# A graph network kernel on one core: the residual biases of four transformer layers move from matmul rows to a GpSimd add

## Chip, cores and metric

One Trainium2 chip, one core of it. The metric is the device time of one execution in microseconds (us); lower is better. The median of 3 runs of the kernel before is 1367.52 us, lowest 1365.2, highest 1370.31.

## What is computed

Four graph blocks over 625 nodes with 512 features and 10,000 edges, each followed by a layer norm of input plus output. The change concerns block 1, four layers of attention and a perceptron, both with a norm whose scale and offset come from a condition vector of each node:

```python
for i in range(NUM_BLOCKS):                  # 4 layers
    y = _cond_layer_norm(x, cond, s1_w[i], s1_b[i], b1_w[i], b1_b[i])
    y = _sparse_attention(y, src, dst, wq[i], bq[i], ..., wo[i], bo[i])   # ends in out @ wo + bo
    x = x + y
    y = _cond_layer_norm(x, cond, s2_w[i], s2_b[i], b2_w[i], b2_b[i])
    y = jax.nn.relu(y @ m_w1[i] + m_b1[i]) @ m_w2[i] + m_b2[i]
    x = x + y
```

The two biases in question are `bo` and `m_b2`, rows of 512 numbers that are added to every node.

## The kernel before, in words

The 625 nodes are 5 tiles of 125 partitions (NT = 5, TILE = 125). X holds the residual in SBUF as 125 x 5 x 512 f32. Products in the layers are made of three passes in a fast f32 form: each operand is split into a high part (by ScalarE, ACT) and a low part (by VectorE, DVE, L1159 for weights), and high x high, high x low and low x high are summed.

Each engine runs its own list in a fixed order, and semaphores with counts tie them together. PSUM banks are handed out by a written plan (BankPlan), which fixes in which order matmul results may take a bank.

A layer runs so: queries, keys, scores of four heads, values, softmax, transposes and weighting by values; then the output projection "o" together with the norm that follows it (norm (i, 2)); the first perceptron product m1 in four columns of 128 features; the second one, m2, together with the norm of the next layer (norm (i+1, 1)). The m2 of layer 3 has no such norm: it is made in pairs of tiles (rows3_normed with i2 = None), and the end of the block follows.

rows3_normed (L1740) is the list of PE for projection and norm: per node tile, the bias row (bias_row L1506 to L1508: a matmul of 33 x 125 by 33 x 512 in bf16 which adds three bf16 parts of the bias), then 4 chunks x 3 passes (L1522), then the factors of the norm (condition, L1688 and L1689: conditions times weights, two matmuls in bf16) and the transposes of the tile two places back (turn_input, L1697). The chunks of the first tile wait each for one input: for "o" for the head's output, for m2 for the low part of one hidden column (hidden_low, L1345).

mid_norm (L1208) is the list of DVE for the same norm: per tile, add the product to X (mid_add, L1200), statistics (L1171, L1175), scale (mid_scale L1182: X minus mean times factor, into XN), shift (mid_shift L1189: times rstd, plus offset), and the low part of the transposed input (mid_low, L1196), which runs two tiles behind. GpSimd (POOL) computes rstd from the variance in two instructions on 125 x 1 (powers, L566 and L567) for each tile; the shift waits for it (rstd_ready1). The first norm, (0, 1), has no product before it: its statistics are taken of the X that block 0 has left, and its five tiles are written out after mid_norm.

Around it on DVE: below the last layer, raw_rest (L1145) and weight_parts (L1148) prepare the condition weights of the next layer, the first ahead of norm (i, 2), the second behind it. After norm (i+1, 1) the first thing on DVE is the low part of wk (weight_low, L1159), for which PE waits before it makes the first keys (arrived("wk"), then L1497). In layer 3 head_weights (L1244, L1245) stands between the hidden low parts.

SyncE (SP) issues the DMAs in a fixed order and waits where a buffer is not free. At the start of the layers: wk, wv, the value bias row, then, when X is complete (x1_ready), X is stored to memory as x1_d in two parts (node_transfer L428, semaphore x1_stored), to be read again at the end of the block. DVE waits for x1_stored before norm (0, 2) (L1336 and L1337), where X is first changed. In each layer SP then loads, each behind a wait for PE: wo, m1, m2, the row of value biases, the condition weights, wq, wk, wv.

The wait and the order in mid_norm before:

```python
                if i == 0:
                    dve.wait_ge(sig("x1_stored"), 32)
                mid_norm(i, 2, "o", i)
```

Of the kernel before, what the change touches and what calls it, by code (L numbers as in the profile page):

```python
# [5 lines left out]
TILE = 125  # L6
# [7 lines left out]
HID2 = 64  # L14
# [3 lines left out]
BIASES = 3 + 2 * LAYERS  # L18
# [94 lines left out]
def build(nc, x, src_t, dst_t, attr_a, attr_b, noise, cols_d,  # L113
          w_qkv, w_o0, w_up0, w_down0, rows0, bias_rows, bias_pick,
# [11 lines left out]
    with ExitStack() as ctx:  # L126
# [54 lines left out]
        BPICK = at(R_ROWS + D + D // 2, (BIASES * TILE + 1) // 2, p=BROWS).bitcast(bf16)[:, 0:BIASES * TILE].rearrange("p (b n) -> p b n", n=TILE)  # L181

# [238 lines left out]
        def _(sp):  # L421
# [66 lines left out]

            def load_raw(layer):
                load(RAW, cond_w[layer, :, :], "raw")  # L490
# [18 lines left out]
            load_row(0)  # L509
            sp.wait_ge(sig("x1_ready"), NT)  # L510
            node_transfer(rows_view(x1_d), X, "x1_stored")

            for i in range(LAYERS):
                B.wait_filled(sp, ("k", i, 3))
# [18 lines left out]
                if i < LAYERS - 1:  # L533
                    load_weight("wq", i + 1)
                else:
                    load(WS3, feat_view(ws3), "ws3")
                B.wait_filled(sp, ("m1", i, FT - 1))
# [12 lines left out]
        def _(pool):  # L550
# [73 lines left out]
            powers(front, pool_chain, 2 * NT)  # L624
            for n in range(2 * LAYERS):
                powers((sig("var_ready1"), sig("rstd_ready1")), pool_chain, n * NT)
            B.wait_filled(pool, ("m1", LAYERS - 1, FT - 1))
# [255 lines left out]
        def _(dve):  # L883
# [324 lines left out]
            def mid_norm(i, n, name, layer):  # L1208

                for t in range(NT):  # L1210
                    mid_add((name, layer, t), (t,))
                    if t == 0:
                        mid_pads(n)
                    mid_stats(t)
                    mid_var(i, n, t)
                    if t in (2, 3):
                        mid_low(i, n, t - 2)
                    mid_scale(i, n, t)
                    if t == NT - 1:
                        mid_low(i, n, t - 2)  # L1220
                    mid_shift(i, n, t)
# [28 lines left out]
            for i in range(LAYERS):  # L1250
# [85 lines left out]
                if i == 0:  # L1336
                    dve.wait_ge(sig("x1_stored"), 32)  # L1337
# [41 lines left out]
            for n, pair in enumerate(PAIRS):  # L1379
                tiles = slice(pair[0], pair[-1] + 1)  # L1380
                mid_add(("m2", LAYERS - 1, n), pair)
# [78 lines left out]
        def _(pe):  # L1460
# [252 lines left out]
            for i in range(LAYERS):  # L1713
# [94 lines left out]
                rows3_normed("o", "wo", OH, OL, out_of_psum(B, "av", i), 2 + 2 * i, i, 2)  # L1808
# [5 lines left out]
                rows3_normed("m2", "m2", HH, HL, lambda f: pe.wait_ge(sig("hidden_low"), FT * i + (f + 1)), 3 + 2 * i,  # L1814
# [165 lines left out]
```

## Time and profile before

| | |
|---|---|
| median of 3 runs | 1367.52 us (1365.2 to 1370.31) |
| profiled execution | 1366.98 us, span in the profile 1365.2 us |
| busy, share of the span | PE 85%, weight load 65%, DVE 64%, ACT 33%, POOL 19% |
| mean granted clock of PE | 0.924 of full speed |
| block 1 (four layers) | about 547 to 1175 us of the span |
| one layer | 155 us |
| bias rows (L1508) | 50 matmuls, 40 of them in the layers; median 426 ns each by the profile |
| POOL in the layers | 40 times two instructions on 125 x 1, no other |

The profile is one execution; its times are counted from the span's start. Matmuls overlap, so their cost is read from the distance between starts, not from the duration. The note in brackets at the end of a timeline line is the idle time of that engine just before and what ended it. "DMA share" in a table of windows is the mean busy share of the 16 DMA engines, "PEclk" the granted clock of PE (1.0 is 2.4 GHz, 0.5 is 1.2 GHz).

### The profile page before, as it was taken

The numbers are of one execution on the slowest core, as the hardware profiler recorded it, in microseconds if no ns is written. First come the engines' busy times: TensorE is split into PE (matmuls) and PEld (weight loads), VectorE is DVE, ScalarE is ACT, GpSimd is POOL, SyncE is SP. The second block draws the span as 40 slices with busy tenths as digits, with TensorE's granted clock in tenths as the row PEclk, the third lists the DMA queues.
The fourth block names the chain that finished last, engine by engine and source line by source line (L and its number), as shares of the span: only waits on it lengthen the run. The fifth ranks groups of instructions, "written<-read, shape, count | busy, mean of one in ns | idle before, by whom it ended". The sixth has DMA issues, their size and how long they took to land.

```text
span 1365.2 us, 15096 instructions
## 1 busy us (share of the span) xinstructions
PE 1162.6 (85%) x5730; PEld 885.8 (65%) x5730; DVE 868.6 (64%) x1536; ACT 456.5 (33%) x673; POOL 265.5 (19%) x313
## 2 busy tenths in 40 slices
PE   5987733668779998799999999999999999879983
PEld 2644511334458986698789877798779877636552
DVE  6676743456545266667766567767766567946885
ACT  1110640000013452246234353245234442215781
POOL 1147438888501001100110001100100001110001
PEclk9988876879889999799999999999999999778897
DMA  6236886312030231211110201112010220100001
GB/s 180 65 90 185 262 282 150 67 34 50 4 124 1 86 99 53 85 62 63 31 41 22 100 24 54 41 62 63 14 49 32 100 62 32 38 0 1 1 1 38
DMA packets 47904, 93.97 MB, mean 69 GB/s; under 512 B 17200, under 2 KB 17600, under 8 KB 46418
## 3 DMA queue, kind: packets, MB, share of 16 engines
q1 hardware_dynamic: 27338, 71.77, 16.5%
q0 software_dynamic: 20480, 20.99, 6.7%
q8 instruction: 62, 1.02, 0.3%
q14 instruction: 24, 0.20, 0.0%
HBM read 74.65 MB, written 17.91 MB: 68 GB/s over the span
## 4 chain that ended last, share of the span: by engine, by line
PE 64%; DVE 13%; POOL 9%; ACT 5%; issue 5%; DMA 3%; SPq 0%; POOLq 0%; DVEq 0%; ACTq 0%
PE ps L1522 15%; PE ps L1469 14%; PE ps L1497 10%; POOL logit_ring L588 6%; PE ps L1502 5%; PE ps L1656 4%; PE ps L1556 4%; POOL arena L582 3%; PE ps L1602 2%; DMA logits_scratch<-arena 2%; PE ps L1627 2%; PE ps L1485 2%; ACT arena L782 1%; PE ps L1508 1%; DVE arena L1421 1%
## 5 line engine op out<-in xcount | busy, mean ns | idle before, releaser
L1469 PE MATMUL ps<-arena 125*128 125x314 f32 (+5 forms) x820 | 225.3, 453 | 15.9 <-DVE neg_max L1028 11.8
L1469 PEld LDWEIGHTS ps<-arena 125*128 125x128 f32 (+5 forms) x820 | 142.1, 186 | 88.6 <-DVE neg_max L1028 17.0
L566 POOL TENSOR_TENSOR var_eps<-mean_var,ln_consts 125x1 f32<-125x1 f32 x70 | 15.6, 223 | 930.6 <-DVE mean_var L1175 565.2
L1627 PE MATMUL ps<-arena 125*125 125x512 f32 x192 | 122.7, 733 | 73.9 <-DVE arena L1057 58.2
L582 POOL DMA_INDIRECT arena<-value_scratch,src_idx x80 | 99.9, 1248 | 75.9 <-issue 33.2
L588 POOL DMA_INDIRECT logit_ring<-logits_scratch,pair_idx x80 | 106.1, 1326 | 24.4 <-issue 24.1
L1556 PE MATMUL ps<-ident,arena 125*125 125x125 f32 x625 | 81.1, 284 | 15.6 <-ACT arena L858 7.7
L1556 PEld LDWEIGHTS ps<-ident,arena 125*125 125x125 f32 x625 | 75.9, 195 | 25.1 <-ACT arena L858 8.9
L1627 PEld LDWEIGHTS ps<-arena 125*125 125x125 f32 x192 | 33.5, 219 | 76.2 <-issue 76.0
L1628 PEld LDWEIGHTS ps<-arena 125*125 125x125 f32 x192 | 41.0, 213 | 56.8 <-issue 56.8
L1497 PE MATMUL ps<-input_high,weight_high 128*128 128x314 f32 x320 | 72.9, 309 | 2.7 <-DVE weight_low L1159 2.7
L782 ACT ACTIVATE arena<-arena,neg_max 125x628 f32<-125x628 f32 x80 | 64.7, 811 | 23.2 <-DVE neg_max L1279 23.2
L1497 PE MATMUL ps<-input_high,weight_low 128*128 128x314 f32 x320 | 72.3, 307 | 0.0
L1159 DVE TENSOR_TENSOR weight_low<-arena,weight_high 128x2048 fp32r<-128x2048 f32 x24 | 54.9, 2286 | 23.3 <-ACT weight_high L753 23.3
L692 ACT ACTIVATE arena<-edge_logits 125x32 f32<-125x32 f32 x20 | 4.6, 229 | 185.5 <-DVE edge_logits L1052 185.5
L763 ACT ACTIVATE input_high<-ps 128x500 fp32r<-128x500 f32 x40 | 23.6, 590 | 119.0 <-PE ps L1697 119.0
L1279 DVE CUSTOM_DVE_ANT_0 arena<-ps,arena 125x628 f32<-125x628 f32 x80 | 60.8, 807 | 3.5 <-PE ps L1469 2.9
L1049 DVE TENSOR_SCALAR arena<-iota_row,dst_f 125x628 f32<-125x628 f16 x80 | 41.5, 580 | 27.7 <-PE ps L1593 27.5
L789 ACT ACTIVATE arena<-ps 125x625 f32<-125x625 f32 x48 | 33.2, 692 | 71.3 <-PE ps L1556 71.3
L1497 PEld LDWEIGHTS ps<-input_high,weight_high 128*128 128x128 f32 x320 | 53.5, 189 | 3.5 <-DVE weight_low L1159 3.5
L753 ACT ACTIVATE weight_high<-arena 128x2048 fp32r<-128x2048 f32 x24 | 45.7, 1905 | 25.6 <-DMA arena<-in_wk 25.6
L1057 DVE TENSOR_TENSOR arena<-arena 125x512 f32<-125x512 f32 x80 | 50.1, 687 | 5.9 <-ACT arena L692 5.9
(267 smaller groups left out, 2618.3 us busy)
## 6 DMA issues: line engine op xcount, KB each, us to landing
logits_scratch<-arena SPq DMA_DIRECT2D x5, 2187.5 KB
arena<-in_m_w SPq DMA_DIRECT2D x8, 1024.0 KB, 6.4
arena<-in_w_up SPq DMA_DIRECT2D x4, 1024.0 KB, 5.5
arena<-in_w_down SPq DMA_DIRECT2D x4, 1024.0 KB, 7.5
arena<-in_wq SPq DMA_DIRECT2D x4, 1024.0 KB, 5.3
arena<-in_wk SPq DMA_DIRECT2D x4, 1024.0 KB, 5.2
arena<-in_wv SPq DMA_DIRECT2D x4, 1024.0 KB, 5.1
arena<-in_wo SPq DMA_DIRECT2D x4, 1024.0 KB, 5.3
```

Of the source, the lines that this page charges most:

```text
L582: g.indirect_dma_start(VG[slot][:, u, :], None, v0_d, bass.IndirectOffsetOnAxis(ap=src_i[:, c:c + 1], axis=0)).then_inc(sig(landed[0]), 16)
L588: g.indirect_dma_start(lg_ring[:, group % 4, u * H0:(u + 1) * H0], None, logits_d, bass.IndirectOffsetOnAxis(ap=pair_i[:, c:c + 1], axis=0 ...
L782: a.activation(P[:, h % 2, t, :], P[:, h % 2, t, :], ACT.Exp, scale=-1.0, bias=negm[:, h % 2, t:t + 1], accum_out=psums[:, h % 2, t:t + 1] ...
L1159: v.tensor_tensor(WLOW[n][:, :, :], WEIGHT[n], WHIGH[n][:, :, :].bitcast(f32), ALU.subtract).then_inc(sig(name + "_low"), 1)
L1279: B.release(("s", i, h, t), v.tensor_tensor_reduce(out=halves(P[:, h % 2, t, :]), in0=B.halves(("s", i, h, t)), in1=halves(LC[:, t, :]), s ...
L1469: last = mm(out_view[:, place:place + HALF_W], w, r[:, lo:lo + HALF_W], start=n == 0, stop=n == len(pairs) - 1 and not open_end)
L1497: mm(r.view(key, 128)[:, place:place + HALF_W], w[:, c, part], x_high[:, c, lo:lo + HALF_W], start=c == 0 and w is high, stop=False)
L1502: last = mm(r.view(key, 128)[:, place:place + HALF_W], high[:, c, part], x_low[:, c, lo:lo + HALF_W], start=False, stop=c == FT - 1)
L1522: last = mm(r.view(key)[:, 512 * b:512 * b + 512], x_part[:, c, tile], w_part[:, c, :], start=bias is None and c == 0 and m == 0, stop=c = ...
L1556: last = nc.tensor.transpose(r.view(key)[:, 128 * t:128 * t + TILE], tile(t), ident[0:TILE, 0:TILE])
L1627: mm(ps[0:TILE, 512 * j:512 * j + 512], onehot, VG[slot][:, u, :], start=False, stop=True, skip_group_check=True)
L1656: last = mm(A.view(("down", pair_n))[:, 512 * b:512 * b + 512], x_part[:, c, tile], w_part[:, c, :], start=False, stop=f == FF0 - 1 and m ...
```

## The change

The biases `bo` and `m_b2` leave the table of bias rows, which shrinks from 11 to 3 entries, and go as rows of their own (residual_rows, 8 x 512). SP loads one row at a time, broadcast to 125 partitions, into a new buffer RESIDUAL_ROW: row 0 ahead of the store of X, each further row when GpSimd has added the one before. GpSimd adds it to all of X in one instruction, after its powers for a norm and after DVE has taken the last scale of that norm from X (scaled1), which is before the product of the next projection is added. DVE waits for that add before the first mid_add of a norm. The wait for x1_stored moves from DVE to GpSimd, ahead of the loop. PE's rows3_normed is called without a bias.

```diff
-BIASES = 3 + 2 * LAYERS
+BIASES = 3
...
+        RESIDUAL_ROW = at(R_ROWS + D + D // 2 + (BIASES * TILE + 1) // 2, 1, D, p=TILE)
...
+            def load_residual_row(n):
+                load(RESIDUAL_ROW[:, 0, :], residual_rows[n, :].partition_broadcast(TILE), "residual_row")
...
             load_row(0)
+            load_residual_row(0)
             sp.wait_ge(sig("x1_ready"), NT)
             node_transfer(rows_view(x1_d), X, "x1_stored")
 
             for i in range(LAYERS):
+                sp.wait_ge(sig("residual_biased"), 2 * i + 1)
+                load_residual_row(2 * i + 1)
                 B.wait_filled(sp, ("k", i, 3))
...
+                if i < LAYERS - 1:
+                    sp.wait_ge(sig("residual_biased"), 2 * i + 2)
+                    load_residual_row(2 * i + 2)
                 B.wait_filled(sp, ("m1", i, FT - 1))
...
+            pool.wait_ge(sig("x1_stored"), 32)
             for n in range(2 * LAYERS):
                 powers((sig("var_ready1"), sig("rstd_ready1")), pool_chain, n * NT)
+                pool.wait_ge(sig("scaled1"), NT * (n + 1))
+                pool.wait_ge(sig("ld_residual_row"), 16 * (n + 1))
+                g.tensor_tensor(X, X, RESIDUAL_ROW.to_broadcast([TILE, NT, D]), ALU.add).then_inc(sig("residual_biased"), 1)
...
                 for t in range(NT):
+                    if t == 0:
+                        dve.wait_ge(sig("residual_biased"), 2 * i + n - 1)
                     mid_add((name, layer, t), (t,))
...
-                if i == 0:
-                    dve.wait_ge(sig("x1_stored"), 32)
                 mid_norm(i, 2, "o", i)
...
                 tiles = slice(pair[0], pair[-1] + 1)
+                dve.wait_ge(sig("residual_biased"), 2 * LAYERS)
                 mid_add(("m2", LAYERS - 1, n), pair)
...
-                rows3_normed("o", "wo", OH, OL, out_of_psum(B, "av", i), 2 + 2 * i, i, 2)
+                rows3_normed("o", "wo", OH, OL, out_of_psum(B, "av", i), None, i, 2)
...
-                rows3_normed("m2", "m2", HH, HL, lambda f: pe.wait_ge(sig("hidden_low"), FT * i + (f + 1)), 3 + 2 * i,
+                rows3_normed("m2", "m2", HH, HL, lambda f: pe.wait_ge(sig("hidden_low"), FT * i + (f + 1)), None,
                              i + 1 if i < LAYERS - 1 else None, 1)
...
-    bias_rows = np.stack([L0["bo"], L0["b2"], *np.stack([L1["bo"], L1["m_b2"]], axis=1).reshape(2 * LAYERS, D),
-                          np.concatenate([L2["b1"], np.zeros(D - HID2, np.float32)])])
+    bias_rows = np.stack([L0["bo"], L0["b2"], np.concatenate([L2["b1"], np.zeros(D - HID2, np.float32)])])
+    residual_rows = np.stack([L1["bo"], L1["m_b2"]], axis=1).reshape(2 * LAYERS, D)
```

## Rows read from the trace of the kernel before

**Rows 1.** Page, part 4: the chain that ended last, by engine.

```profile
PE 64%; DVE 13%; POOL 9%; ACT 5%; issue 5%; DMA 3%; SPq 0%; POOLq 0%; DVEq 0%; ACTq 0%
```

**Rows 2.** Timeline, norm (0, 2): start, duration, engine, line, operation, out<-in.

```profile
661.08 0.38 PE L1689 MATMUL ps<-cond_weight_parts,cond_parts 100*125 100x512 bf16 x1
661.38 0.43 PE L1508 MATMUL ps<-arena 33*125 33x512 bf16 x1
661.74 0.50 PE L1522 MATMUL ps<-weight_high,attended_high 128*125 128x512 f32 x1
...
662.52 0.68 DVE L1200 TENSOR_TENSOR arena<-arena,ps 125x512 f32<-125x512 f32 x1
...
669.24 0.68 DVE L1200 TENSOR_TENSOR arena<-arena,ps 125x512 f32<-125x512 f32 x1
...
672.85 0.69 DVE L1200 TENSOR_TENSOR arena<-arena,ps 125x512 f32<-125x512 f32 x1
...
677.04 0.69 DVE L1200 TENSOR_TENSOR arena<-arena,ps 125x512 f32<-125x512 f32 x1 [0.56 <-PE ps L1522]
```

**Rows 3.** Timeline, norm (1, 1), with the product m2 of layer 0.

```profile
696.16 0.81 DVE L1345 TENSOR_TENSOR hidden_low<-arena,hidden_high 128x628 fp32r<-128x628 f32 x1 [0.48 <-ACT hidden_high L824]
...
697.10 0.42 PE L1522 MATMUL ps<-weight_high,hidden_high 128*125 128x512 f32 x1
...
698.02 0.69 DVE L1200 TENSOR_TENSOR arena<-arena,ps 125x512 f32<-125x512 f32 x1 [1.05 <-PE ps L1522]
...
713.98 0.69 DVE L1200 TENSOR_TENSOR arena<-arena,ps 125x512 f32<-125x512 f32 x1 [0.57 <-PE ps L1522]
```

**Rows 4.** Timeline, end of block 1: the first add of the last m2.

```profile
1172.63 1.20 DVE L1200 TENSOR_TENSOR arena<-arena,ps 125x1024 f32<-125x1024 f32 x1
```

**Rows 5.** Timeline of norm (0, 1); two windows (length, engines busy, PEclk, DMA share, GB/s).

```profile
546.91 0.86 SPq L428 DMA_DIRECT2D block_input_scratch<-arena  x2
...
548.92 0.55 POOL L567 TENSOR_TENSOR rstd<-var_eps,ln_consts 125x1 f32<-125x1 f32 x1
...
550.74 0.74 DVE L1189 SCALAR_TENSOR_TENSOR arena<-arena,rstd,ps 125x512 f32<-125x512 f32 x1
...
547.00:548.00 1.00, 0.71 (x2) 0.51 (x3) 0.88 (x5) 0.52 (x1) 0.00 (x0) 0.50 1.03 399
...
554.75:555.00 0.25, 0.25 (x3) 0.04 (x1) 0.00 (x0) 0.20 (x1) 0.25 (x1) 0.50 0.03 8
```

**Rows 6.** Timeline around the only long GpSimd instruction in block 1.

```profile
1158.21 0.69 DVE L1244 TENSOR_TENSOR arena<-arena 128x512 f32<-128x512 f32 x1
1158.93 0.69 DVE L1245 TENSOR_REDUCE arena<-arena 128x8 f32<-128x512 f32 x1
...
1159.28 1.01 POOL L628 COPY arena<-ident 16x1000 f32<-16x1000 f32 x1 [15.12 <-PE ps L1502]
1159.66 1.18 DVE L1244 TENSOR_TENSOR arena<-arena 128x512 f32<-128x512 f32 x1
```

**Rows 7.** Timeline, end of norm (1, 1) and start of layer 1.

```profile
715.96 0.55 POOL L567 TENSOR_TENSOR rstd<-var_eps,ln_consts 125x1 f32<-125x1 f32 x1
...
719.66 2.28 DVE L1159 TENSOR_TENSOR weight_low<-arena,weight_high 128x2048 fp32r<-128x2048 f32 x1
...
721.99 0.56 PE L1497 MATMUL ps<-input_high,weight_high 128*128 128x314 f32 x2 [0.92 <-DVE weight_low L1159]
```

**Rows 8.** Timeline, DVE behind norm (0, 1) and behind norm (0, 2).

```profile
564.57 2.28 DVE L1159 TENSOR_TENSOR weight_low<-arena,weight_high 128x2048 fp32r<-128x2048 f32 x1
...
682.72 2.34 DVE L1148 SCALAR_TENSOR_TENSOR cond_weight_parts<-arena,cols 100x2048 bf16<-100x2048 bf16 x1
```

**Rows 9.** Windows (PE, PEld, DVE, ACT, POOL busy; PEclk, DMA share, GB/s).

```profile
542.00:543.00 1.00, 0.21 (x1) 0.00 (x0) 0.85 (x3) 0.00 (x0) 0.78 (x2) 1.00 0.00 0
544.00:545.00 1.00, 0.00 (x0) 0.00 (x0) 0.83 (x2) 0.00 (x0) 0.22 (x1) 0.69 0.79 283
564.00:565.00 1.00, 1.00 (x6) 1.00 (x6) 1.00 (x3) 0.00 (x0) 0.00 (x0) 0.57 0.00 0
```

More of the change, by code:

```diff
@@ L113, in build @@
 def build(nc, x, src_t, dst_t, attr_a, attr_b, noise, cols_d,
-          w_qkv, w_o0, w_up0, w_down0, rows0, bias_rows, bias_pick,
+          w_qkv, w_o0, w_up0, w_down0, rows0, bias_rows, bias_pick, residual_rows,
           f_w1, f_w2, cond_w, wq, wk, wv, wo, m_w1, m_w2, rows1,
@@ L1961 @@
         w_qkv=L0["Wqkv"], w_o0=L0["Wo"], w_up0=L0["W1"], w_down0=L0["W2"],
-        rows0=L0["bqkv"][2 * D:], bias_rows=bias_rows, bias_pick=bias_pick,
+        rows0=L0["bqkv"][2 * D:], bias_rows=bias_rows, bias_pick=bias_pick, residual_rows=residual_rows,
         f_w1=L1["f_w1"], f_w2=f_w2, cond_w=cond_w,
```

## The prediction

> **What bounds the kernel now.** I read the chain of work that ended last, then the timeline around each place that the diff touches. The matrix engine (PE) carries 64% of the chain [rows 1], so its bias rows may be worth something; but whether each one sits on the chain has to be read norm by norm, because inside a norm PE, DVE and GpSimd pass every node tile around.
>
> **The bias rows that go.** 40 of the 50 matmuls of L1508 are the layers': five before each output and second perceptron projection. Their price is read from starts, because matmuls overlap: the second factor matmul starts at 661.08, the bias row 0.30 later, the first weight matmul 0.36 after that [rows 2]. Without the bias the weight matmul takes its place and still has to follow a bf16 matmul, so I keep the 0.36 and take 0.30 us for each; ends: nothing (hidden) and 0.66 (both gaps gone).
>
> What of it reaches the chain:
> - Norm after attention, layers 0 to 2. DVE begins it late, at 662.52, straight from its work on the condition weights (L1145), which the change leaves where it is; PE's first sum has been ready for over a microsecond. The add for tile 3 starts 3.61 us after that for tile 2, with no idle time; the one for tile 4 comes 4.19 later, of which 0.56 is a wait for PE [rows 2]. PE gives 1.5 us, but DVE can only use the 0.56: 3 x 0.56 = 1.7 us.
> - The same norm in layer 3 has no such work ahead (the code does it only below the last layer). From the first add to the last DVE needs 3.5 + 3.4 + 3.6 + 3.6 = 14.1 us (a tile with a low part takes the 3.61, one without some 0.2 less), PE the 15.96 of [rows 3], as its work per tile is the same, and 14.8 afterwards. PE stays last: 5 x 0.30 = 1.5 us.
> - Norm after the perceptron, layers 0 to 2. In tile 0 the fourth chunk waits for the last hidden low part, done at 696.97; its matmul starts at 697.10, so only 0.1 us can be gained there. From the first add (698.02) to the last (713.98) are 15.96 us; 1.2 less is 14.8, still above the 14.1 of DVE. So 0.1 + 4 x 0.30 = 1.3 us, three times 3.9 [rows 3].
> - Last perceptron: when its sums are added (1172.63), DVE comes straight from other work, with no idle time [rows 4]. Five bias rows go from PE, DVE starts no sooner: 0.
>
> Gain: 1.7 + 1.5 + 3.9 = **7.1 us**. The shorter bias table at the front takes perhaps a microsecond from DVE, while PE runs its projections without a gap; 0.
>
> **The wait for the stored block input.** X must not be changed before its copy is in memory. This wait stood on DVE before the second norm, where the store was long done. Now it stands on GpSimd ahead of the variance powers of the first norm, and queued behind it are all powers of that norm; DVE's shift waits for these. The two stores are issued at 546.91, and the DMA engines are busy until 554.75 [rows 5]. Ahead of them in the queue comes one new load, the first residual row (125 x 2 KB = 256 KB); at 399 GB/s that is 0.65 us. So GpSimd is released at about 555.7 (0.3 for the completion). The first power then took 0.19 + 0.07 + 0.55, so rstd is there at 556.6, where the first shift started at 550.74 [rows 5]. After it every tile's shift, transposes and factors follow one another as before: **+6.0 us**, undiminished. Ends: 5.0 (no completion time, no added load) and 7.5.
>
> PE sits at 1.2 GHz in this stretch. It fell there while idle, and came back near the end of the slice 564 to 565, about 2 us after PE had restarted [rows 9]. It comes back at some other point of a work stream that is 6 us later: 0.5 us added, between nothing and 1.7.
>
> **The GpSimd add.** Eight times, GpSimd adds a row to X (125 x 2560, f32, two SBUF inputs) after the last scale of a norm. No row shows a long GpSimd add. The nearest is its copy, 1000 elements of one input in 1.01 us [rows 6]: 2.6 us for 2560 if the second input were free, 5.2 us if it costs as much as the first. I take 5.2, as the copy is limited by moving elements, not by arithmetic; the far ends are 2.6 and 10.3 (twice that again). Read alone it is cheap: the next norm's first add (698.02) comes 18 us after the add can start in a norm after attention, and some 100 us after in one after the perceptron. SP waits for it too before it loads the next row: after the attention norm that wait ends near 685, and what is queued behind it, the wk load, has to wait for PE's last perceptron column anyway, 10 us later. After the perceptron norm the loads queued behind are over 30 us away. The row loads move 2 MB over 600 us: 0. The extra wait of DVE before each norm is met long before: 0.
>
> What is not free is the port to SBUF. In layer 3 the DVE product of two SBUF inputs takes 0.69 us; the one that fell on the GpSimd copy (1159.28 to 1160.29) started at 1159.66 and took 1.18, that is 0.49 lost out of an overlap of 0.63 [rows 6]. So DVE work with two SBUF inputs all but stands still under a GpSimd instruction. The Trainium skill (SBUF — State Buffer, "Who interferes with whom") has it as a lock: of two such instructions the second to issue blocks until the first is done. By the row 78% of an overlap is lost, by the rule all of it; over 2.1 us they differ by 0.5.
>
> Which DVE work falls into it:
> - Norm after the perceptron, layers 1 to 3. The last scale is over and the last power ends at 716.51, so the add runs from 716.6 to 721.8. DVE's remaining shift and low parts read PSUM and one SBUF input and should pass. But the low part of wk (two SBUF inputs, 2.28 us) starts at 719.66, and PE has already stood idle 0.92 us for it when it goes on at 721.99 [rows 7]. It now starts at 721.8: **+2.1 us**, three times 6.3.
> - Layer 0: the add runs from 566.5 to 571.7 in the shifted time. The low part of wk, at 564.57 before [rows 8], is due at 570.6 and ends at 574.0; PE would want it at 573.5. +0.5.
> - Norm after attention: the add holds 679.7 to 684.9; the weight parts at 682.72 [rows 8] move back to 684.9 and end at 687.2. The first hidden low part slips by 1.5 us, the next is due 3.5 us later and is on time, and the weight parts are needed only by the factors of tile 0, 10 us on. 0.
>
> PE then stands idle for 3.0 us in each of the three norms. Its clock fell once about 2 us into an idle stretch: PE stopped at 542.2, and the slice 544 to 545 has 0.69 [rows 9]. I let it fall in half of the three, and lose 1.1 us each time (the 2.1 us at half rate seen after the restart): +1.6; ends 0 and 5.
>
> **Sum** against the profiled execution's own 1366.98 us: -7.1 + 6.0 + 0.5 + 6.3 + 0.5 + 1.6 = +7.8, that is 1374.8. The median of the runs shown is 0.5 above the profiled one, so **1375.3 us**.
>
> The Trainium skill (GPSIMD Engine Reference, "Performance versus the Vector engine") times a GpSimd add of 2048 f32 elements at 4497 ns. An estimate from it is 5.6 us for 2560, which would add 0.4 in each of four norms, 1.7 in all, to give 1377.
>
> **Rivals.**
> 1. *The port lets both through* (or the add takes under 3.0 us, the point from which it ends before 719.66). Then the +6.3, +1.6 and the +0.5 of layer 0 are gone: 1367.5 - 7.1 + 6.5 = 1366.9, no change. For it: the GpSimd gathers of the edge phase run beside two-input DVE work without a trace of it in that work's mean. Against it: the 1.18 us [rows 6]. 0.20.
> 2. *The bias rows are worth more, and the port costs nothing*: both gaps (0.66) vanish, and DVE turns out to follow; half of the 26 us reached the chain as 13. 1367.5 - 13 + 6.5 = 1361.0, not slower but faster. Its place is PE's stream within the seven norms; it decides if PE, not DVE, sets the last add. Against: the adds without idle time [rows 2]. 0.07.
> 3. *Everything of DVE stops under the add*: the last shift and three low parts stand at each norm's end, before PE can go on. The shift due at 716.9 would start at 721.8: 4.9 us in each of eight norms, 39, in place of the 8.4 that the port costs in my sum: 1406. Against: the reduce with one input (1158.93 to 1159.62) overlapped the same copy unslowed, though it had begun first [rows 6]. 0.08.
>
> **How the numbers follow.** My forecast has 0.65. Its own range is 1370 to 1381: the low end has gains of 9 and no clock falls, the high end an add of about 6.5 us. The whole range reaches down over rival 1 to 1365 and up to 1382; rivals 2 and 3 are left out. A measurement can tell about 0.5%, 6.8 us, from no change. Above 1374.4 lies two thirds of my forecast's own range by weight (0.44), with rival 3 that is 0.52 slower. Within: a third of the forecast and rival 1, 0.41. Faster: 0.07.
>
> **What would show it.** Right: a GpSimd tensor_tensor of 125x2560 in eight places at 5 to 6 us; the first shift of the first norm about 6 us later, DVE waiting there for rstd and GpSimd for a store; the low part of wk at about 4.4 us, or started late, with PE waiting some 3 us for it in layers 1 to 3. PE's last tile of the attention norms followed by no wait of DVE. Wrong: a low part of 2.3 us beside the add (rival 1); shifts over 1 us beside it (rival 3); norms shortened by more than 1.5 us (rival 2). A store that completes before 550 would take the 6.0 away, and the change would be about even.

## The result and the profile after

The changed kernel took 1375.11 us (median of 10 runs, 1371.36 to 1382.92), the kernel before on the same chip 1368.57 (10 runs, 1364.12 to 1375.36). The ratio is 1.0054, with the interval 1.0036 to 1.0072: slower by half a per cent, or 6.5 us of medians. The profiled execution took 1373.03 us, its span is 1371.2. The forecast was 1375.3.

The page of the changed kernel: its first two lines, the chain by engine (to be read against [rows 1]), and of the groups the new add, the low parts of the weights and the matmuls that wait for them (columns: line, engine, operation, tiles, forms, count | busy us, mean ns | idle before, and what ended it).

```profile
span 1371.2 us, 15049 instructions
...
PE 1144.2 (83%) x5690; PEld 886.9 (65%) x5690; DVE 880.7 (64%) x1536; ACT 456.6 (33%) x673; POOL 316.0 (23%) x321
...
PE 53%; DVE 19%; POOL 11%; ACT 6%; issue 6%; DMA 4%; SPq 0%; DVEq 0%; POOLq 0%; ACTq 0%
...
L1513 PE MATMUL ps<-input_high,weight_high 128*128 128x314 f32 x320 | 75.6, 319 | 9.7 <-DVE weight_low L1174 9.7
...
L1174 DVE TENSOR_TENSOR weight_low<-arena,weight_high 128x2048 fp32r<-128x2048 f32 x24 | 63.3, 2637 | 23.3 <-ACT weight_high L768 23.3
```

```profile
L641 POOL TENSOR_TENSOR arena<-arena 125x2560 f32<-125x2560 f32 x8 | 45.3, 5657 | 2.4 <-DVE arena L1197 2.4
```

PE has fallen from 64% of the chain to 53%, DVE has risen from 13% to 19%, GpSimd from 9% to 11%. The add is there eight times, at 5.66 us. PE is idle for 9.7 us in all, 3.2 in each of three layers, before the first product of a layer, until the low part of wk arrives; before it was 2.7, three times the 0.92 of [rows 7].

**The wait for the store**, timeline of the changed kernel, norm (0, 1) (start, duration, engine, line, operation, out<-in, [idle before <- what ended it]), to be read against [rows 5]; and two windows of it (length, PE, PEld, DVE, ACT, POOL busy; PEclk, DMA share, GB/s).

```profile
548.23 0.55 DVE L918 TENSOR_SCALAR arena<-arena,mean_var,rstd 125x512 f32<-125x512 f32 x1 [0.71 <-POOL rstd L578]
548.80 1.50 SPq L430 DMA_DIRECT2D block_input_scratch<-arena  x2
...
551.98 0.75 DVE L1197 SCALAR_TENSOR_TENSOR arena<-arena,mean_var,ps 125x512 f32<-125x512 f32 x1
559.27 0.19 POOL L577 TENSOR_TENSOR var_eps<-mean_var,ln_consts 125x1 f32<-125x1 f32 x1 [11.07 <-DMA block_input_scratch<-arena]
559.53 0.55 POOL L578 TENSOR_TENSOR rstd<-var_eps,ln_consts 125x1 f32<-125x1 f32 x1
...
560.19 0.75 DVE L1204 SCALAR_TENSOR_TENSOR arena<-arena,rstd,ps 125x512 f32<-125x512 f32 x1 [7.46 <-POOL rstd L578]
```

```profile
555.00:556.00 1.00, 0.00 (x0) 0.00 (x0) 0.00 (x0) 0.00 (x0) 0.00 (x0) 0.50 0.35 129
558.00:559.00 1.00, 0.00 (x0) 0.00 (x0) 0.00 (x0) 0.00 (x0) 0.00 (x0) 0.50 0.17 66
```

X counts as ready here at 548.23, the start of the last instruction that makes it. The first shift comes 11.96 us later; before it was 4.41 us (546.33 to 550.74). So the wait costs 7.55 us, and from 552.8 to 559.2 no engine computes. The DMA engines move the last bytes at 129 and then 66 GB/s, where [rows 5] show 399 just behind the issue of the store. That rate is not the store's alone. The loads of wk and wv, 1 MB each, are ahead of it in SP's list; by the trace they land at 549.33 and 552.15 in the changed kernel and at 547.46 and 550.28 before, so behind the issue of the store both times. How much of the store's time they make was not tried.

**The port**, timeline at the end of norm (1, 1), DVE and GpSimd, to be read against [rows 7]; below it three steps of the chain behind it, and windows there and at the same place a layer later (columns as above).

```profile
724.32 5.64 POOL L641 TENSOR_TENSOR arena<-arena 125x2560 f32<-125x2560 f32 x1
...
724.74 0.74 DVE L1204 SCALAR_TENSOR_TENSOR arena<-arena,rstd,ps 125x512 f32<-125x512 f32 x1
725.39 0.67 DVE L1211 TENSOR_TENSOR input_low<-ps,input_high 128x500 fp32r<-128x500 f32 x1
726.90 0.68 DVE L1211 TENSOR_TENSOR input_low<-ps,input_high 128x500 fp32r<-128x500 f32 x1 [0.83 <-ACT input_high L778]
727.49 4.61 DVE L1174 TENSOR_TENSOR weight_low<-arena,weight_high 128x2048 fp32r<-128x2048 f32 x1
```

```profile
727.58 4.54 DVE weight_low L1174
...
732.16 3.33 PE ps L1513 x16
...
737.44 2.32 PE ps L1513 x16
```

```profile
733.00:734.00 1.00, 1.00 (x9) 1.00 (x8) 0.32 (x1) 0.65 (x1) 0.00 (x0) 0.86 0.00 0
735.00:736.00 1.00, 1.00 (x5) 1.00 (x5) 0.00 (x0) 0.00 (x0) 0.00 (x0) 0.50 0.00 0
738.00:739.00 1.00, 1.00 (x9) 1.00 (x8) 0.03 (x1) 0.94 (x2) 0.00 (x0) 1.00 0.00 0
...
890.00:891.00 1.00, 1.00 (x5) 1.00 (x5) 0.34 (x1) 0.00 (x0) 0.00 (x0) 0.50 0.00 0
893.00:894.00 1.00, 1.00 (x6) 1.00 (x5) 0.00 (x0) 0.00 (x0) 0.00 (x0) 0.50 0.00 0
```

The add ends at 724.32 + 5.64 = 729.96. The low part of wk, of two SBUF inputs, starts at 727.49 and ends at 732.10, 2.14 us behind the add, while its own work takes 2.28 [rows 7]. Beside the same add the shift takes 0.74 us and the low parts of the input 0.67 and 0.68; these read PSUM and one SBUF tile. So the instruction with two SBUF tiles stands still until the add is done, and the others beside it are not slowed. Then PE is back, and its clock goes to 1.2 GHz for 3.4 us (733.7 to 737.1): 16 matmuls that run partly in this stretch took 3.33 us, and 16 behind it 2.32. In the next two layers it stays there for 6.8 us (887.3 to 894.1 and 1044.3 to 1051.2).

**The norms.** The adds of mid_norm (L1215) in norm (1, 1), against [rows 3], and PE between its third and fourth tile, against [rows 2]; below them the second weight matmul of norm (0, 2) before the change, the one that follows the last PE line of [rows 2].

```profile
708.01 0.69 DVE L1215 TENSOR_TENSOR arena<-arena,ps 125x512 f32<-125x512 f32 x1 [1.13 <-PE ps L1538]
...
718.28 0.68 DVE L1215 TENSOR_TENSOR arena<-arena,ps 125x512 f32<-125x512 f32 x1
...
721.82 0.68 DVE L1215 TENSOR_TENSOR arena<-arena,ps 125x512 f32<-125x512 f32 x1
```

```profile
714.86 0.38 PE L1705 MATMUL ps<-cond_weight_parts,cond_parts 100*125 100x512 bf16 x1
714.89 0.59 PE L1538 MATMUL ps<-weight_high,hidden_high 128*125 128x512 f32 x1
715.32 0.39 PE L1538 MATMUL ps<-weight_low,hidden_high 128*125 128x512 f32 x1
```

```profile
662.08 0.40 PE L1522 MATMUL ps<-weight_low,attended_high 128*125 128x512 f32 x1
```

From the first add to the last are 721.82 - 708.01 = 13.81 us, where it was 15.96; the last one no longer waits. All seven norms now take 13.8 us, those after attention in layers 0 to 2 too (14.52 before). The adds of DVE follow without a wait, 3.54 us apart. PE is close behind: its own distance from tile to tile is 3.65 us, where it was 4.20.

**Where the time went.** The stages of block 1, each from one start on DVE to the next, in the profiled executions. "First shift" and "layer 0" are the store's wait and the work up to norm (0, 2); a wk stage goes from the last add of a norm (i, 1) to the first add of norm (i, 2) and holds wk; the tail goes from the last add of m2 to the end of the span.

| stage | before | after | after - before |
|---|---|---|---|
| up to X ready | 546.33 | 548.23 | +1.9 |
| first shift | 4.41 | 11.96 | +7.6 |
| layer 0 | 111.78 | 112.95 | +1.2 |
| norms (i, 2), four | 14.52, 14.53, 14.53, 15.97 | 13.81, then 13.80 each | -4.3 |
| norms (i, 1), three | 15.96, 15.99, 15.97 | 13.81, 13.82, 13.81 | -6.5 |
| wk stages | 103.38, 103.39, 101.90 | 107.21, 108.40, 106.43 | +13.4 |
| between a norm (i, 2) and the next norm, last m2 | | | +0.2 |
| tail | 180.99 | 173.62 | -7.4 |
| span | 1365.2 | 1371.2 | +6.0 |

Two lines of it the prediction does not have: the start of block 1, which comes 1.9 us later here and 3 us sooner than here in another execution of the same kernel (e10, X ready at 545.28), and the tail.

### The profile page after: what moved, and what is told of

It is laid out like the page before. It is cut to its first block, busy times and chain, and to the rows that moved or that the text cites. A ratio compares the mean times of both kernels' runs of the same rounds, so it can differ in the third digit from the quotient of the medians.

```text
span 1371.2 us, 15049 instructions
## 1 busy us (share of the span) xinstructions
PE 1144.2 (83%) x5690; PEld 886.9 (65%) x5690; DVE 880.7 (64%) x1536; ACT 456.6 (33%) x673; POOL 316.0 (23%) x321
## 4 chain that ended last, share of the span: by engine, by line
PE 53%; DVE 19%; POOL 11%; ACT 6%; issue 6%; DMA 4%; SPq 0%; DVEq 0%; POOLq 0%; ACTq 0%
PE ps L1485 15%; PE ps L1513 9%; PE ps L1538 7%; POOL logit_ring L599 6%; PE ps L1518 5%; PE ps L1672 4%; PE ps L1572 4%; POOL arena L593 3%; DMA logits_scratch<-arena 2%; PE ps L1643 2%; DVE bn_stats L1186 2%; DVE arena L1215 2%; PE ps L1618 2%; DVE arena L1204 2%; DVE weight_low L1174 2%
## 5 line engine op out<-in xcount | busy, mean ns | idle before, releaser
L599 POOL DMA_INDIRECT logit_ring<-logits_scratch,pair_idx x80 | 111.6, 1395 | 24.4 <-issue 24.4
L1572 PE MATMUL ps<-ident,arena 125*125 125x125 f32 x625 | 78.1, 277 | 16.9 <-ACT arena L873 9.7
L1572 PEld LDWEIGHTS ps<-ident,arena 125*125 125x125 f32 x625 | 73.0, 188 | 26.4 <-ACT arena L873 10.8
L1174 DVE TENSOR_TENSOR weight_low<-arena,weight_high 128x2048 fp32r<-128x2048 f32 x24 | 63.3, 2637 | 23.3 <-ACT weight_high L768 23.3
L1513 PE MATMUL ps<-input_high,weight_low 128*128 128x314 f32 x320 | 75.1, 317 | 0.0
L1513 PEld LDWEIGHTS ps<-input_high,weight_high 128*128 128x128 f32 x320 | 55.7, 197 | 10.6 <-DVE weight_low L1174 10.5
L1513 PEld LDWEIGHTS ps<-input_high,weight_low 128*128 128x128 f32 x320 | 56.1, 198 | 0.0
L1518 PE MATMUL ps<-input_low,weight_high 128*128 128x314 f32 x320 | 55.6, 318 | 0.0
```

The costliest lines, as they stand in the source:

```text
L599: g.indirect_dma_start(lg_ring[:, group % 4, u * H0:(u + 1) * H0], None, logits_d, bass.IndirectOffsetOnAxis(ap=pair_i[:, c:c + 1], axis=0 ...
L1174: v.tensor_tensor(WLOW[n][:, :, :], WEIGHT[n], WHIGH[n][:, :, :].bitcast(f32), ALU.subtract).then_inc(sig(name + "_low"), 1)
L1513: mm(r.view(key, 128)[:, place:place + HALF_W], w[:, c, part], x_high[:, c, lo:lo + HALF_W], start=c == 0 and w is high, stop=False)
L1518: last = mm(r.view(key, 128)[:, place:place + HALF_W], high[:, c, part], x_low[:, c, lo:lo + HALF_W], start=False, stop=c == FT - 1)
L1572: last = nc.tensor.transpose(r.view(key)[:, 128 * t:128 * t + TILE], tile(t), ident[0:TILE, 0:TILE])
```

## Experiments

All are edits of the changed kernel unless it is said otherwise, and each was timed beside the kernel before on its own chip. Theory: three terms that stand apart, the store's wait (some 8 us), the block of the port on wk with the half clock behind it (some 13 us), and the bias rows (10.8 us gained).

**e1, the powers first.** The wait for the store goes behind the powers of the first norm, ahead of the add that needs it.

```
-            pool.wait_ge(sig("x1_stored"), 32)
             for n in range(2 * LAYERS):
                 powers(...)
+                if n == 0:
+                    pool.wait_ge(sig("x1_stored"), 32)
                 pool.wait_ge(sig("scaled1"), NT * (n + 1))
```

> The kernel after, with GpSimd's wait for the stored block input set behind the five powers of the first norm instead of ahead of them. Theory (the wait costs what DVE stood idle before the first shift, 7.5 us): the first shift again about 4.4 us after the start of the store, and 7 to 8 us less, so 1367 to 1368 where the kernel before has 1368.6. Rival (the store's completion was never the limit; the first shift waits for the stretch of half clock or the factors, or the 7.5 us come back later in the half-clock stretch): less than 3 us are won, 1372 or more.

1365.62 us (12 runs) against 1367.47 (29 runs): 0.9989 (0.9971 to 1.0007). The first shift is back at 4.41 us behind X ready, exactly. GpSimd in norm (0, 1) of e1, waiting for DVE's statistics and for no store:

```profile
545.69 1.89 SPq L430 DMA_DIRECT2D block_input_scratch<-arena  x2
...
547.44 0.19 POOL L577 TENSOR_TENSOR var_eps<-mean_var,ln_consts 125x1 f32<-125x1 f32 x1 [2.36 <-DVE mean_var L1191]
```

So the 7.6 us are all the wait's place in GpSimd's list, and it need not cost anything. The wk stages keep 2.3 to 3.7 us (105.70, 107.05, 104.99): the other term stands apart from this one. By its time e1 is 9.5 us under the changed kernel, or 8.9 by the two ratios, more than the 7 to 8 expected. In its profile the way from X ready to the last add of m2 is 8.7 us shorter (640.70 for 649.35), 7.55 of it at the first shift.

**e2, the add behind wk.** After a perceptron norm GpSimd first waits for the low part of wk.

```
                 pool.wait_ge(sig("ld_residual_row"), 16 * (n + 1))
+                if n % 2 == 0:
+                    pool.wait_ge(sig("wk_low"), n // 2 + 1)
                 g.tensor_tensor(X, X, RESIDUAL_ROW..., ALU.add)...
```

> The kernel after, with the GpSimd add behind a norm (i, 1) held back until the low part of wk is made. Theory (the port is shut for two-input work during the add, and nothing else is hurt): the low part of wk takes 2.3 us again where it took 4.6, PE waits 0.9 us for it or a little more, since DVE now ends the norm, its clock does not fall there, and 11 to 14 us are won: 1361 to 1364. Rival (the add only moves its collision to the low parts of queries and keys, or to the masks, and PE waits there): less than 6 us are won, 1369 or more.

1365.75 us (12 runs), 0.9987 (0.9967 to 1.0006), some 9 us under the changed kernel, which is less than the 11 to 14 expected. The low part of wk for layer 1 in e2:

```profile
721.54 2.28 DVE L1176 TENSOR_TENSOR weight_low<-arena,weight_high 128x2048 fp32r<-128x2048 f32 x1
```

wk takes 2.28 us again in all four layers, and the wk stages are 103.37, 103.37 and 101.40, as before or better. In the profiled execution the tail, 181.09 here, takes 7.5 us of what these stages give (below).

**e3, both.** The two edits together.

> The kernel after with both moves: the wait for the store behind the first powers, and the add of a norm (i, 1) behind the low part of wk. Theory (the two costs are separate and add up, and the gain of the bias rows stays): 7.5 and some 9 us less than the changed kernel, about 1358, which is 9 to 11 us under the kernel before (ratio 0.992 to 0.994). Rival (the two share a cost, for example the one stretch of half clock in layer 0, or DVE sets a floor): no better than either move alone, 1363 to 1366.

1356.58 us (6 runs) against 1367.68 (17 runs): 0.9918 (0.9892 to 0.9943). It beats the kernel before by 11 us and the changed one by 17 or more. The savings of e1 and e2 add up: the two are independent, each worth 8 to 9 us. The GpSimd add and DVE behind wk in e3, layer 1:

```profile
720.53 5.71 POOL L644 TENSOR_TENSOR arena<-arena 125x2560 f32<-125x2560 f32 x1 [5.60 <-DVE weight_low L1177]
```

```profile
721.94 4.98 DVE L1289 TENSOR_TENSOR query_low<-arena,query_high 128x628 fp32r<-128x628 f32 x1 [0.80 <-ACT query_high L792]
726.85 0.80 DVE L1291 TENSOR_TENSOR key_low<-arena,key_high 128x628 fp32r<-128x628 f32 x1
```

The block has not gone: it now holds query_low for 4.98 us instead of 0.8. The stage is no longer for it, since nobody needs that tile so soon. A blocked instruction costs what its reader is late, not what it is long.

**e4, no add at all**: no rows, no add, no waits for them, and the store's wait back on DVE. It leaves out the two biases.

```
-                pool.wait_ge(sig("scaled1"), NT * (n + 1))
-                pool.wait_ge(sig("ld_residual_row"), 16 * (n + 1))
-                g.tensor_tensor(X, X, RESIDUAL_ROW..., ALU.add)...
```

> The bias rows are gone from PE, and there is no GpSimd add, no residual row and no moved wait: the two biases are left out of the sum. Theory (a bias row costs 0.54 us where it is last, DVE then sets the pace of every norm): the seven norms shorten by 0.7 (attention, layers 0 to 2) and 2.2 us (the four others), 10.8 in all, against the kernel before: 1357 to 1359. Rival (a bias row costs the 0.30 us of the prediction, and the rest of the 10.8 came from something else in the changed kernel): 7 us, 1361 to 1362.

1356.90 us (6 runs), 0.9919 (0.9895 to 0.9944). This is the price of the bias rows alone, 11 us, and it is e3's time: in e3 the add, its loads and its waits cost nothing that the times can tell.

**e5, the rows back** beside everything that the change added. The row is the third of the short table, a bias of another block, so the products get a foreign bias.

```
-                rows3_normed("o", "wo", OH, OL, out_of_psum(B, "av", i), None, i, 2)
+                rows3_normed("o", "wo", OH, OL, out_of_psum(B, "av", i), 2, i, 2)
```

> The changed kernel with its add, and the bias rows back on PE as well (a row of the short table, so a bias is added that does not belong). Theory (a bias row costs PE 0.54 us, and only PE): the norms take 14.5 and 16.0 us again as before the change, 10.8 us more than the changed kernel: 1384 to 1387. Rival (in the changed kernel DVE sets the pace by the add or its waits, and not by the missing rows): less than 6 us more, 1381 or less, and norms of under 14.5 us.

1385.95 us (6 runs), 1.0129 (1.0105 to 1.0153). The norms are at 14.5 and 15.9 us again, by their stages 10.5 us over those of the changed kernel (107.1 against 96.7): the rows' worth from this side. The added parts alone cost some 18 us against the kernel before.

**e6, five adds** of 512 elements instead of one of 2560.

```
-                g.tensor_tensor(X, X, RESIDUAL_ROW..., ALU.add).then_inc(sig("residual_biased"), 1)
+                for t in range(NT):
+                    g.tensor_tensor(X[:, t, :], X[:, t, :], RESIDUAL_ROW[:, 0, :], ALU.add).then_inc(...)
```

> The kernel after, with the GpSimd add cut into five, one for each node tile (125x512). Theory of the lock (who has the port keeps it for one instruction): the low part of wk is held by the one piece that runs when it is issued, at most 1.2 us, and then has the port to itself while the next piece waits: it takes 2.3 to 3.5 us, PE is idle less than in the changed kernel and its clock falls in fewer of the three norms, 3 to 9 us won. Rival (the port is shared in time between the two): the low part of wk still takes 4.4 us or more, and the pieces end no later than the whole did: within 2 us of the changed kernel, 1373 to 1377.

1365.82 us (12 runs), 0.9995 (0.998 to 1.001). GpSimd and DVE of e6 at the place of the rows above:

```profile
724.70 8.28 POOL L642 TENSOR_TENSOR arena<-arena 125x512 f32<-125x512 f32 x5
```

```profile
727.88 2.71 DVE L1175 TENSOR_TENSOR weight_low<-arena,weight_high 128x2048 fp32r<-128x2048 f32 x1
...
732.17 1.48 DVE L1287 TENSOR_TENSOR query_low<-arena,query_high 128x628 fp32r<-128x628 f32 x1 [0.80 <-ACT query_high L790]
```

wk is held for 0.43 us instead of 2.33, and the five adds take 8.28 us from first to last. That can't be read against the single add of 5.64, as five pieces take longer by themselves: in norm (3, 2) of e6, where no such DVE work stands beside them, it is 6.23. The 2.05 us more are in one piece, the fourth here, which takes 3.33 us instead of 1.28:

```profile
728.40 3.33 POOL L642 TENSOR_TENSOR arena<-arena 125x512 f32<-125x512 f32 x1
```

```profile
1146.82 6.23 POOL L642 TENSOR_TENSOR arena<-arena 125x512 f32<-125x512 f32 x5
```

wk ends at 730.59 and this piece 1.14 us later, about the length of a piece. So now GpSimd waited for DVE: the block lasts as long as the instruction that holds the port, and it works in both directions. With the port's term nearly gone, the store's wait (11.64 to the first shift) is what is left.

**e7, the wait alone**: the kernel before, with the one edit that GpSimd waits for the store ahead of its powers and DVE no longer does.

> The kernel before, with nothing changed but the wait for the stored block input, which goes from DVE to GpSimd ahead of the first powers; no residual row is loaded. Theory (the wait alone does it): DVE stands idle before the first shift for 5 to 7.5 us, a little less than in the changed kernel as the row load is not in the queue, and the whole takes 5 to 8 us more than the kernel before, 1373 to 1376. Rival (the store is late only because of the row load ahead of it): under 3 us more, 1370 or less.

1374.51 us (12 runs), 1.0043 (1.0024 to 1.0063). First shift 10.07 us behind X ready, 5.7 later than before, and every other stage of the layers within 0.2 us of it. GpSimd in e7:

```profile
546.22 0.86 SPq L428 DMA_DIRECT2D block_input_scratch<-arena  x2
...
554.80 0.19 POOL L566 TENSOR_TENSOR var_eps<-mean_var,ln_consts 125x1 f32<-125x1 f32 x1 [9.19 <-DMA block_input_scratch<-arena]
```

Released 8.58 us after the first issue. In the changed kernel it is 10.47 (548.80 to 559.27). The wait alone makes 5.7 of the 7.6; the other 1.9 come with something that the change adds in front of the store.

**e9, the first row behind the store**, to ask whether it is the load of the residual row.

```
-            load_residual_row(0)
             sp.wait_ge(sig("x1_ready"), NT)
             node_transfer(rows_view(x1_d), X, "x1_stored")
+            load_residual_row(0)
```

> The changed kernel, with the load of the first residual row issued behind the store of the block input instead of ahead of it. Theory (most of the wait is the store itself, behind the loads of wk and wv; the row adds its transfer and stretches the store's thin end): DVE stands idle before the first shift for 6 to 7 us instead of 7.5, about 1 us won, 1373 to 1376. Rival (the row load ahead of the store is what makes it late): 3 us or more won in that wait, 1372 or less.

1372.11 us (12 runs), 1.0026 (1.0007 to 1.0045), 1.6 us under the changed kernel on the same chip (e10), between what the theory and the rival expected. The stage decides it: the wait shrinks by 1.7 and not by 3 or more. First shift at 10.26, that is 1.7 us sooner than 11.96, and the release 8.77 us after the issue:

```profile
550.65 0.85 SPq L430 DMA_DIRECT2D block_input_scratch<-arena  x2
...
559.42 0.19 POOL L577 TENSOR_TENSOR var_eps<-mean_var,ln_consts 125x1 f32<-125x1 f32 x1 [9.38 <-DMA block_input_scratch<-arena]
```

The 256 KB row, issued 3.3 us ahead of the store, held it by 1.7 us, where the prediction had 0.65 from bytes and rate. In its issues the same shows: the two stores took 1.50 us to issue behind the row, 0.85 without it.

**e8, the add in pieces, each right behind its tile's scale**, between the powers of the norm; for the first norm the wait for the store goes behind the powers.

```
+                for t in range(NT):
+                    if n:  # var_eps and rstd of tile t, as in powers
+                        ...
+                    pool.wait_ge(sig("scaled1"), n * NT + t + 1)
+                    g.tensor_tensor(X[:, t, :], X[:, t, :], RESIDUAL_ROW[:, 0, :], ALU.add).then_inc(...)
```

> The wait for the store behind the first powers, and the add cut into five, each piece directly behind DVE's scale of its tile, between GpSimd's powers. Theory (the port matters only for DVE work with two SBUF inputs, of which a norm has none, and a piece of 1.2 us fits between two tiles' powers): only the last piece is left at a norm's end and is over before the low part of wk; no shift is longer or later, and the time is that of the kernel without any add, about 1357 to 1359. Rival (the pieces delay the powers that stand behind them, or slow the shifts and low parts beside them): the norms take over 14.2 us each, 1361 or more.

1357.66 us (6 runs), 0.9926 (0.99 to 0.9951): equal to e3 within what can be told. GpSimd in norm (1, 1) of e8:

```profile
699.10 1.29 POOL L647 TENSOR_TENSOR arena<-arena 125x512 f32<-125x512 f32 x1
701.60 0.19 POOL L644 TENSOR_TENSOR var_eps<-mean_var,ln_consts 125x1 f32<-125x1 f32 x1 [1.21 <-DVE mean_var L1196]
...
702.39 1.27 POOL L647 TENSOR_TENSOR arena<-arena 125x512 f32<-125x512 f32 x1
```

GpSimd is idle for 1.2 us before the power shown, so the pieces fit into its gaps; the norms take 13.88 instead of 13.80.

**e10, the changed kernel again**, for the tail.

> The changed kernel once more, unchanged. Theory (the stages of the layers are fixed, and what differs from run to run is where PE's clock falls): the same sum over the layers up to the last add of block 1 within 3 us, and from there to the end about 181 us, as in every other kernel here, where its first profile had 173.6; span 1374 to 1380. Rival (the change itself shortens the part behind the layers): again 174 us from the last add to the end.

1373.68 us (12 runs, 1368.48 to 1384.41), 1.0041 (1.0019 to 1.0063). The tail is 173.62 us again, as the rival had it and not the theory. From X ready to the last add e10 takes 652.7 us where the first profile had 649.35, a little more than the 3 us allowed. The reason is a stage that the table above shows as equal, from a norm (i, 2) to the next norm: it takes 22.6 us in e10 three times, instead of 21.05, because PE's clock falls to 1.2 GHz there for 3.4 us (at 689.8, 846.8 and 1003.8). Among all profiles it falls there in 9 of 27 places where the bias rows are gone (none of them in the changed kernel's first profile), and in none of 9 where they are still on PE. Without the rows PE stands idle at the end of such a norm, 1.46 and 0.87 us, for DVE, which it did not before; but in e4 and e8 it does so too and the clock falls in none of their 6 places, so the cause is not shown. What is shown is that the changed kernel can lose 1.5 us a place here, which neither the forecast nor the table of its first profile has.

Windows from the last add to the end: before, after, e10, e3 (columns as above):

```profile
1184.20:1365.20 181.00, 139.17 (x613) 90.47 (x611) 124.13 (x224) 84.61 (x156) 9.22 (x22) 0.83 0.03 8
```

```profile
1197.60:1371.20 173.60, 130.77 (x613) 84.81 (x611) 123.42 (x224) 84.73 (x156) 9.17 (x22) 0.87 0.03 8
```

```profile
1198.00:1371.60 173.60, 130.81 (x613) 84.87 (x611) 123.43 (x224) 84.73 (x156) 9.17 (x22) 0.87 0.03 8
```

```profile
1174.40:1356.00 181.60, 140.73 (x613) 91.41 (x611) 124.02 (x224) 84.57 (x156) 9.17 (x22) 0.82 0.02 8
```

The same 613 matmuls, the same work of DVE, ACT and GpSimd, and 7.4 to 8 us apart: what differs is the granted clock, 0.87 of full speed against 0.82 or 0.83. Both kernels have falls up to 43 us behind the last add. Then it falls three more times before, at 46, 77 and 91 us; in the changed kernel it stays up until near the end. The windows of one us at the same 91 us behind the last add, before and after:

```profile
1275.00:1276.00 1.00, 1.00 (x6) 1.00 (x5) 1.00 (x2) 1.00 (x2) 0.00 (x0) 0.50 0.00 0
```

```profile
1288.00:1289.00 1.00, 1.00 (x6) 0.48 (x5) 0.97 (x2) 1.00 (x3) 0.00 (x0) 1.00 0.00 0
```

The code of the tail is the same in e1 to e6 and e8, and they have 180.7 to 181.6 us. So it is not what the change does there. The three short ones (after, e9, e10) have their last adds at 1197.6, 1199.4 and 1198.0 us, the long ones at 1172.7 to 1189.4, but e5 at 1202.2: lateness alone doesn't make it. What does separate them is where in the work the clock first falls: 6.4 to 6.5 us before the last add in the three short ones, and in the nine long ones either 4.0 to 4.9 us (e5, before, e7) or 7.3 to 8.3 us (the other six) before it. Whether that decides the rest was not tried and stays open, and whether every timed run of the changed kernel has the short tail can't be told from a profile.

## Why the prediction was right

The time was right, 1375.3 against 1375.11, and so was the verdict of slower. The mechanisms and their signs were right too, but the nearness of the number is luck. The terms that the forecast names add to +11.4 us in the profile, where it had +7.8. A tail shorter by 7.4 us and a start later by 1.9, which it did not name, bring the profile back to about +6.

- **Bias rows: forecast 7.1, measured 10.8.** The term that was too small is the price of one matmul, 0.30 us, taken from "it still has to follow a bf16 matmul, so I keep the 0.36". Where no bias row stands between, the first weight matmul starts 0.03 us behind the second factor matmul, and the next one 0.43 later (714.86, 714.89, 715.32). With the bias row the second weight matmul started 1.00 us behind the factor (661.08 to 662.08), now it is 0.46: a row is worth 0.54 us. It is nearly the far end of the bound (0.66). In the attention norms of layers 0 to 2 DVE's own work ends the gain, as the step for them said: 0.71 to 0.73 measured for 0.56. In the four others 2.15 to 2.17 us were measured for 1.3 and 1.5; that is four times 0.54, so there PE's saving came through whole, and it ends just where DVE's own pace begins. The adds without idle time were read rightly for layers 0 to 2. For the norms that PE sets, the forecast stopped at 14.8 us where DVE's pace is 13.8; the sum of 14.1 for it was right to 0.3. e4, 11 us, has the same from its time. The last m2 gave 0, as forecast (31.00 and 31.04 us to its add, 11.58 both times from there to its last).
- **The wait: forecast 6.0, measured 7.6.** The mechanism, the place and the victims (powers, shift, then the whole norm) were as forecast, and e1 shows it by taking it away. Two sizes were off. The row ahead of the store cost 1.7 us, not 0.65 (e9). And the end of the store was taken as the end of DMA activity plus 0.3 us, 8.1 us behind the issue without the row, where e7 and e9 have 8.6 and 8.8. Together the release came 10.5 us behind the issue instead of 8.8 (546.91 to 555.7). The clock's 0.5 would be in the 1.2 us of layer 0.
- **The port: forecast 6.3 + 1.6 in the three norms, measured 13.4.** That DVE's two-input work stands still is right, and for nearly the whole overlap: 2.33 us of 2.47, where the forecast took 2.1. The rule of the Trainium skill (SBUF — State Buffer, "Who interferes with whom"), that the second instruction blocks until the first is done, fits the trace better than the 78% of [rows 6]: wk ends 2.14 us behind the add. e6 shows the lock from the other side. The add took 5.66, as the estimate from the Trainium skill (GPSIMD Engine Reference, "Performance versus the Vector engine") gave, 5.6, not 5.2. The larger miss is the clock: it fell in all three norms, not in half of them, for 3.4 us in the first and 6.8 in the others, and cost more than the 1.1 forecast. It does not always fall: over the five profiles in which wk is held in this way (after, e1, e5, e9, e10) it fell in 13 of 15 places, with PE idle for 3.2 us before it in all of them. A stage with the block and no fall takes 105.70 (e1, layer 1), one with a fall of 3.4 us 107.21, one with 6.8 us 108.40; without block and fall it is 103.37 (e2, e3). So the block costs 2.33 us, the short fall 1.5, the long one 2.7: 7.0 for the blocks and 6.9 for the clock, less 0.5 that the stage of layer 3 is shorter without the bias rows (e2, e3, e4).
- **Layer 0**: forecast 0.5 for the port and 0.5 for the clock behind the wait, measured 1.2. The two do not add: over the kernel before, e1 with the port alone has 1.25, e2 with the wait and the add behind wk 0.98, e3 with neither 0.3, and e7 with the bare wait 0.1. How much is whose stays open. **Weight parts behind the attention norm**: forecast 0. The trace shows them at 4.64 us (from 2.34), and the next add no later:

```profile
692.62 4.64 DVE L1163 SCALAR_TENSOR_TENSOR cond_weight_parts<-arena,cols 100x2048 bf16<-100x2048 bf16 x1
697.18 0.80 DVE L1360 TENSOR_TENSOR hidden_low<-arena,hidden_high 128x628 fp32r<-128x628 f32 x1
```

  From the last add of the attention norm to the first add of the next are 21.06 us, 20.98 before: the cover named held. (The 22.6 us of e10 in this stage are the clock's, and no term of the forecast.)
- **The tail: forecast nothing, measured -7.4.** Without it the profiled execution would have been 1380 us, within the range but 5 above the forecast.
- **Rivals.** 1 is out (wk 4.61, not 2.28). 3 is out (the shift at 0.74 beside the add). Of 2, one half is right: both gaps nearly vanished, but DVE did not follow, and of the 26 us it let 10.8 through instead of 13. The port, which that rival had free, was not.

Its conclusion, slower, holds on the terms alone: -10.8 + 7.6 + 1.2 + 13.4. It holds for this placement only. The same change with the wait one step later and the add behind wk is 0.8% faster than the kernel before.

## What to carry to other kernels

When work moves to an idle engine, two things decide more than its length: what is queued behind the wait that it brings, and which instruction of the neighbour shares its port at that moment. Move the wait directly ahead of what needs it, and place the long instruction where the blocked neighbour has slack, or cut it into pieces that fit gaps; here that turned +0.5% into -0.8%. To price a small matmul between others, take the distance of the matmuls on both sides of it with and without one, not its own gap.

## What was unexpected of the hardware

- A load of 256 KB issued 3.3 us ahead of a store delayed the store's completion by 1.7 us, more than twice its bytes at the rate seen (0.65 us).
- The store's last microseconds ran at 129 and 66 GB/s, and its completion is what a waiter sees: 8.6 to 8.8 us after the issue, 10.5 behind the row, with the last of the load of wv landing 3.3 to 3.6 us after that issue.
- Blocking between GpSimd and DVE is mutual: of five short adds one took 3.33 us instead of 1.28 because DVE's instruction held the port before it. A product of a PSUM tile, an SBUF tile and one scalar for each partition passed freely beside the add.
- The same 613 matmuls of the tail took 173.6 or about 181 us, by where the clock fell. That is as large as the effect under study, so a difference of half a per cent has to be read stage by stage before it is credited to an edit.
